# First product of the set experts: the loop over the sum's steps moved outside the loop over the four column tiles

**Profiler page.** One profiled execution on the slowest core, in us unless ns is written; L12 is line 12 of the kernel. 1 busy time (PEld: TensorE's weight loads), 2 busy tenths in 40 slices (PEclk: granted clock), 3 DMA queues, 4 the chain that ended last, 5 costly groups with the idle time before them and its releaser, 6 DMA issues. The chain is left out here.

```text
span 1404.4 us, 19695 instructions
## 1 busy us (share of the span) xinstructions
PE 1222.9 (87%) x6488; PEld 963.7 (69%) x6489; DVE 682.6 (49%) x1510; ACT 399.1 (28%) x673; POOL 126.5 (9%) x143
## 2 busy tenths in 40 slices
PE   4999794789998899870889999799999999689999
PEld 2232572678887788760778888678787887559787
DVE  7878775555556655545532222323343333642542
ACT  1010311444455354420223333221212120163210
POOL 0000000123232223234000000000000000100000
PEclk9999797789999999995889999899999999889999
DMA  2000007386559686724302445422213120212000
GB/s 101 0 0 0 1 0 288 102 307 230 185 197 319 244 307 240 256 94 128 121 0 91 150 170 190 150 97 91 97 60 127 60 68 1 106 48 91 16 23 23
DMA packets 79455, 167.79 MB, mean 119 GB/s; under 512 B 5888, under 2 KB 22704, under 8 KB 78896
## 3 DMA queue, kind: packets, MB, share of 16 engines
q1 hardware_dynamic: 72448, 149.58, 30.0%
q0 software_dynamic: 3360, 11.01, 2.5%
q10 hardware_dynamic: 3600, 6.56, 1.2%
HBM read 137.50 MB, written 29.62 MB: 119 GB/s over the span
## 5 line engine op out<-in xcount | busy, mean ns | idle before, releaser
L886 PE MATMUL ps_h<-rowsT,w_sb 128*128 128x128 f32 x1536 | 187.6, 286 | 16.8 <-DMA w_sb<-in_L_ffn_w 15.8
L886 PEld LDWEIGHTS ps_h<-rowsT,w_sb 128*128 128x128 f32 x1536 | 186.6, 202 | 20.7 <-issue 18.9
L102 PE MATMUL ps_y<-w_hl,hT_hl 128*128 128x512 f32 x576 | 142.1, 403 | 14.4 <-DVE hT_hl L968 14.2
L102 PEld LDWEIGHTS ps_y<-w_hl,hT_hl 128*128 128x128 f32 x576 | 107.6, 190 | 42.9 <-DVE hT_hl L968 18.7
L1033 PE MATMUL ps_a<-hw,countT 128*128 128x512 f32 x512 | 122.9, 392 | 6.2 <-DVE hw L1518 6.2
L1033 PEld LDWEIGHTS ps_a<-hw,countT 128*128 128x128 f32 x512 | 95.8, 188 | 28.5 <-issue 6.0
L102 PE MATMUL ps<-meanT,w_hl 128*128 128x512 f32 x384 | 94.7, 396 | 4.6 <-DVE w_hl L1342 4.6
L102 PE MATMUL ps<-xnT,w_hl 128*128 128x512 f32 x384 | 92.2, 389 | 0.0
L102 PE MATMUL ps_o<-f_hl,big_hl 128*128 128x512 f32 x384 | 90.6, 396 | 1.7 <-DVE big_hl L1716 1.7
L102 PEld LDWEIGHTS ps<-meanT,w_hl 128*128 128x128 f32 x384 | 73.6, 192 | 20.5 <-DVE w_hl L1342 5.0
L968 DVE TENSOR_TENSOR hT_hl<-hT,hT_hl 128x512 fp32r<-128x512 f32 x48 | 44.4, 928 | 87.8 <-ACT hT_hl L934 81.4
(11 more groups left out here) (284 smaller groups left out, 1663.1 us busy)
## 6 DMA issues: line engine op xcount, KB each, us to landing
w_sb<-in_L_ffn_w SPq DMA_DIRECT2D x32, 2048.0 KB, 9.7
hT_dram<-h_hl SPq DMA_DIRECT2D x16, 1024.0 KB, 4.0
w<-in_L_gnn_Wl SPq DMA_DIRECT2D x8, 1024.0 KB, 7.3
w<-in_L_gnn_Wr SPq DMA_DIRECT2D x8, 1024.0 KB, 9.4
hT_first<-hT_dram SPq DMA_DIRECT2D x16, 512.0 KB, 4.3
hT_last<-hT_dram SPq DMA_DIRECT2D x16, 512.0 KB, 4.4
y_dram<-y_out ACTq DMA_DIRECT2D x25, 256.0 KB
affine<-in_L_ffn_b SPq DMA_DIRECT2D x16, 256.0 KB, 9.5
```

Of the source, the lines that this page charges most:

```text
L102: ins = pe.matmul(ps, left(a, i), right(b, i), start=start and u == 0, stop=stop and u == len(terms) - 1, **kw)
L886: ins = pe.matmul(ps_h[:, f, :], w1_sb[:, b, c, f * P:(f + 1) * P], rowsT[:, c, :], start=c == 0, stop=c == DC - 1)
```

**Starting point.**

| what | before |
|---|---|
| device time, median of 3 (lowest to highest) | 1405.67 us (1405.17 to 1407.13) |
| profiled execution, its span | 1404.4 us |
| TensorE matmul busy, share of the span | 1222.9 us, 87% |
| TensorE weight load busy | 963.7 us, 69% |
| VectorE busy | 682.6 us, 49% |
| ScalarE busy | 399.1 us, 28% |
| the first product (1264.80 to 1299.64): TensorE busy, granted clock | 34.81 of 34.84 us, 1.00 |

**Computes.**

```python
# D = 512; t = 16 tokens in a group, so 64 groups g; E = 16 and Sets = 4, so 64 sets; F = 32
grouped = x.reshape(B, S // t, t, D)
cont_logits = jnp.einsum('bgtd,des->bgtes', grouped, controller) + tie
cont_perm = (cont_logits == jnp.max(cont_logits, axis=-3, keepdims=True)).astype(x.dtype)
intermediate = jnp.einsum('bgtd,desf->bgtesf', grouped, f1)
inner = jnp.einsum('bgtesf,bgtes->bgesf', intermediate, cont_perm)
inner = jax.nn.relu(inner)
inter2 = jnp.einsum('bgesf,esfd->bgesd', inner, f2)
result = jnp.einsum('bgesd,bgtes->bgtd', inter2, cont_perm)
x = x + result.reshape(B, S, D)
```

**Patch.** For each accumulator q, the two inner loops change places. Before, the four steps of one set's sum ran one after another in one column tile, and the next tile followed. Now a step c is done for all four column tiles before the next step, so that four sums are open at once in the accumulator, and consecutive matmuls are in different column tiles. The number, the shapes and the operands of the matmuls stay. The flag `skip_group_check` belongs to the building of the program and adds no instruction.

```diff
                 for q in range(QC):
                     if q >= 2:
                         pe.wait_ge(hidden_ready, q - 1)
-                    for j in range(4):
-                        s = 4 * q + j
-                        for c in range(DC):
+                    for c in range(DC):
+                        for j in range(4):
+                            s = 4 * q + j
                             ins = pe.matmul(ps_o[j * SF:(j + 1) * SF, q % 2, 0:NG],
                                             f1_sb[:, c, s * SF:(s + 1) * SF], takenT[:, c, :, s],
-                                            start=c == 0, stop=c == DC - 1, tile_position=(0, j * SF))
+                                            start=c == 0, stop=c == DC - 1, tile_position=(0, j * SF),
+                                            skip_group_check=True)
                     ins.then_inc(hidden_done, 1)
```

**Forecast.** The prediction took TensorE to bound the first product, 34.81 us on the last chain, and the output loop behind it. With no work removed and a likeliest change of zero, it forecast 1405.7 us, range 1396 to 1409.5.

**After the run.** Run time stayed within half a per cent, up by 0.41%.

| what | before | after |
|---|---|---|
| device time, median of 7 each | 1407.02 us (1405.17 to 1408.28) | 1413.61 us (1408.95 to 1414.85) |
| ratio after to before | | 1.0041, 95% interval 1.0029 to 1.0053 |
| profiled execution, its span | 1404.4 us | 1412.2 us |
| first matmul of the first product starts | 1264.83 | 1266.42 |
| first multiply of the output loop starts | 1300.30 | 1307.80 |

The kernel became slower by 0.41%, which is 5.8 us of 1407. (The ratio is that of the means of six executions each, the profiled ones left out; the quotient of the two medians would be 1.0047.) Of the 7.8 us between the two profiled executions, 1.6 us lie ahead of the first product, where the two programs are the same, and 0.3 us behind it. The stretch itself holds 5.9 us, so the loss is there.

What follows compares the result with a forecast made beforehand.

Steps and rivals of the forecast that it cites:

- a loss in this stretch shows almost fully in the time: First product, on the chain that ended last for 34.81 us: its loss or gain shows almost fully in the time.
- The tiles do not run beside each other, so the order is worth little: First product: no step into another tile shortened 0.57 us by some 0.1 us, so no overlap was expected.
- The quicker stretch: First product, old order: four matmuls in 0.48 us beside two of 0.57, read as 0.12 against 0.143 us a matmul.
- The likeliest is a change of zero, from 4.1 us less to 1.8 us more: First product: a mix of paces as now, no change; within 0.2% had a chance of 0.50.
- The two bounds, 30.7 and 36.6 us for the stretch: First product: 256 matmuls all at the quicker 0.12 us, or all at the slower 0.143 us.
- Slower by over 0.2%: Whole kernel: the outcome of a time more than 0.2% longer, given a chance of 0.22.
- If tiles overlap, the f2 parts set the pace, two per 5.8 us, and the time falls to 1392 us: First product, strongest other case: 3.4 + 1.15 + 1.23 us a round, time 1392.4 us; faster by over 0.2%: 0.28.
- the 21.5 us that the prediction had summed: First product if tiles overlap: some 4 us of start and three rounds of 5.8 us.

**Why the prediction was wrong.**

**The main cause of the measured outcome.** The new order lets the matmuls of four column tiles overlap, and all of them read moving columns that lie 256 bytes apart at the same place within that step. These reads collide: the matmuls gain only a sixth (66.9 to 56 ns for a record), and ScalarE and VectorE, which split f2 into its rounded half and the rest at the same time, are starved. VectorE's subtraction went from 1.23 to 4.71 us (medians) and ScalarE's copy from 1.15 us to a median of 1.68 and as much as 4.81 us. The parts of f2 (load, copy, subtract) then set the pace, at 9.66 us for two, and the stretch from the first matmul to the output loop grew from 35.47 to 41.38 us. That is the whole loss of 0.41% (0.29 to 0.53), 5.8 us of 1407; the prediction was right that a loss in this stretch shows almost fully in the time. The proof is the change of one address, in one execution of a kernel that multiplies other rows with the same amount of work: with the tiles' columns taken from sets 64 bytes apart, the new order kept its loop and its 256-byte step, the copies took 1.06 us and the subtractions 1.23 us, and the stretch took 26.05 us. With the tiles 16 KiB apart at the same place within the step it took 41.24 us.

**"The tiles do not run beside each other, so the order is worth little": this step failed.** It was read from the distances between the changes of column tile in the old order (0.57, 0.57 and 0.48 us for four matmuls), none of which was shorter by a hidden matmul. But neighbours in different tiles do run beside each other: with the moving columns of neighbouring matmuls 64 bytes apart, a record followed the one before after 27.8 ns with the four tiles in turn, and after 54.7 ns with one tile after another (both kernels multiply other rows with the same amount of work). The old trace had a sign of it, though not in those distances. By the starts of its 512 matmul records, the first four stand 93 to 112 ns apart; from the fifth on they start in pairs, the two of a pair 5 to 38 ns apart; and the record that ends the first accumulator is the 36th to start, where 32 belong to it. This reads as the second half of one tile's records beside the first half of the next tile's, through the whole stretch, so that no single change of tile could stand out.

The quicker stretch, too, was no pace of a tile. By the same starts four matmuls took 0.56, 0.57, 0.57 and 0.44 us in turn, and the 0.44 us fall where the last tile of one accumulator meets the first tile of the next; their sets 4q + 3 and 4q + 4 are neighbours across a border of 16 bytes, if takenT begins at such a border. With the old order's neighbouring steps 64 bytes apart, all of these stretches took 0.44 us. So the unequal paces fit the same collision, but no run tested that border by itself.

**"The likeliest is a change of zero, from 4.1 us less to 1.8 us more": wrong, and not for its size.** The two bounds, 30.7 and 36.6 us for the stretch, were paces of the matmuls, and the matmuls did come near the better one: with the parts of f2 moved behind the product, it took 31.06 us against 35.06 us for the old order in the same place. That they came near it is luck, since the bound was worked out for tiles that do not overlap. The sum had no term for what the matmuls do to other engines. It treated ScalarE's and VectorE's durations as fixed, and this is the step that turned the outcome: with overlap and fixed durations the kernel would have become faster, as the case of overlapping tiles below shows.

**"Slower by over 0.2%" stood at 0.22 without a mechanism that reaches it.** All matmuls at the slower pace of the old order would have cost 1.8 us, which is 0.13%, and the upper end of the range, 1409.5 us, was this plus a little. The measured 1413.61 us lies outside the range, and the way there was not among the cases.

**"If tiles overlap, the f2 parts set the pace, two per 5.8 us, and the time falls to 1392 us": the mechanism was right, the sizes were not.** The f2 parts did set the pace. But the 3.4 us for the load, 1.15 for the copy and 1.23 for the subtraction were taken from a time in which these two were hardly starved; measured, the round was 3.19 + 1.69 + 4.73 us and two small hand-overs, 9.66 us, and the start, up to the first load on the chain, took 1282.93 - 1266.42 = 16.51 us in place of some 4. Where the collision was taken away, the forecast of this case came about: with the columns packed side by side the new order's stretch took 23.45 us (4.35 us up to its first load on the chain), near the 21.5 us that the prediction had summed, and the kernel was faster, 0.9932 of the time before (0.9911 to 0.9953).

**What the trace could have told.** In the kernel before, the copy of f2 took 1.15 us beside the first product, and the output loop's copy of the same shape (128x1024, f32 to the rounded type) took 1.06 us. This tenth was the same starving in a weak form: with the old order's neighbouring steps 64 bytes apart, the copy of f2 took 1.05 us beside the matmuls.

**The pages.** The Trainium skill, page "TensorE: Matmul & The Clock Gate", Part 3 (packing small matmuls), says that matmuls in different column tiles run concurrently; the runs agree, with 27.8 ns a record for four tiles in turn against 54.7 ns for one tile after another, both with neighbouring matmuls 64 bytes apart. The Trainium skill, page "SBUF — State Buffer", section "Who interferes with whom", says that only the port pair that VectorE and GpSimd share causes contention. The runs here disagree: a VectorE instruction went from 1.23 to 4.71 us while GpSimd showed no busy time in the stretch, and a change in the place of TensorE's columns alone brought it back to 1.23 us; the measurement decides.

**What to carry to other kernels.**

When a loop order lets matmuls overlap, look at where in memory the overlapping ones read: f32 moving columns 256 bytes apart at the same place within that step collided, and tiles 64 bytes apart within it did not. Distances between 4 and 64 bytes from tile to tile, and steps between 4 and 256 bytes, were not tried. When you forecast that one engine becomes faster, list what the other engines do in the same stretch, and ask which of their durations could grow. Before the loops are turned round, try the layout: here the packed operand gave 0.63% to the old order too, where the turned loop alone lost 0.41%.

**What the runs showed of the hardware.**

- TensorE's reads of its moving columns from SBUF can slow ScalarE and VectorE. With four overlapping tiles at the same place in the step, a 128x1024 f32 copy on ScalarE took up to 4.81 us (median 1.68) instead of 1.06, a 128x1024 subtraction on VectorE 4.71 us (median) instead of 1.23, and a relu of 64 columns from PSUM up to 1.85 us instead of 0.23. With two tiles in turn the copy's and the subtraction's medians were 2.40 and 2.28 us. The loads from memory into the same buffers kept a median of 3.2 to 3.5 us beside the starved engines.
- The pace of an f32 record with 64 moving columns and 32 weight columns, all at a granted clock of 1.00: 66.9 ns (one tile after another, 256-byte step, same place), 54.7 ns (the same with steps 64 bytes apart), 31.6 ns (one tile after another, packed), 56 ns (four tiles, same place), 27.8 ns (four tiles, 64 bytes apart), at most 17.2 ns (four tiles, packed; 64 records in 1.10 us). The first four records of the stretch, which start one by one with one tile after another, stood 92 to 112 ns apart with the 256-byte step and 55 ns packed.
- That packed columns are faster agrees with the Trainium skill, page "SBUF — State Buffer", section "Door 1: The DMA port swizzle", which says that an access to a new 16-byte line pays a penalty. The collision by place within a wider step is not in that rule: tiles 16 KiB apart at the same place were as slow (a stretch of 41.24 us) as tiles 4 bytes apart (41.38 us).
- A quicker product can cost clock. In the packed new order TensorE waited 3.2 us and then 1.6 us for relus that stood behind the parts of f2. The granted clock was still 1.00 in the group between the two waits and 0.50, the lower level (1.2 GHz), in the groups after the second: 64 records took 1.94 us in place of 1.10.

```profile
1273.77 1.10 PE L1765 MATMUL ps_o<-takenT,f_sb 128*32 128x64 f32 x64 [3.21 <-ACT hidden L1810]
1276.43 1.94 PE L1765 MATMUL ps_o<-takenT,f_sb 128*32 128x64 f32 x64 [1.56 <-ACT hidden L1810]
```
